# Unread identity products in TensorE's waits around a cross attention

### Which function is being tuned?

```python
x = x + _L0_xattn_ref(_layernorm(x), ctx_1024, ...)   # pooled context makes a 3x3 kernel per head; convolved scores
x = x + _L0_attn_ref(_layernorm(x), ...)              # linear attention, sigmoid features, gate
x = x + _L0_ffn_ref(_layernorm(x), ...)               # 16 experts, top 2, and a shared one
x = x + _L1_xattn_ref(_layernorm(x), ctx_1024, ctx_1024, ...)  # softmax attention over 12,544 rows, 16 heads
x = x + _L1_attn_ref(_layernorm(x), ...)              # retention: decay mask, group norm, gate, gelu branch
x = x + _L1_ffn_ref(_layernorm(x), ...)               # low rank: U1, V1, gelu, U2, V2
```

### What does the change do?

A helper issues `count` products of the 128x128 identity with 256 columns of the constants, in float32, into a bank that nothing reads at that time. It is called 46 times over from the end of the convolution to the queries, and 47 times over behind the cross attention, each time ahead of a wait of TensorE. Nothing else is changed.

```diff
+            def spare(to, count):
+
+                for _ in range(count):
+                    nc.tensor.matmul(bank[:, to, 0:2 * P], ident, const[:, 0:2 * P], start=True, stop=True)
...
             turn_prob(2)
+            spare(7, 1)
             apply_prob(2)
+            spare(7, 1)
             turn_prob(3)
+            spare(7, 1)
             pe_s.done(apply_prob(3), "pv0")
+            spare(7, 1)
             dve_s.wait(pe, "o0")
...
             pe_s.done(last, "o0_t")
+            spare(7, 1)
             dve_s.wait(pe, "o0T")
...
+            spare(7, 5)
             turn("xn2", xn, "xn2_t")
+            spare(7, 1)
             dve_s.wait(pe, "xT2")
...
             pe_s.done(last, "qkvh1")
+            spare(7, 5)
             act_s.wait(pe, "kq1")
...
             pe_s.done(last, "kv1")
+            spare(7, 2)
             dve_s.wait(pe, "kv_blocks")
...
             pe_s.done(last, "num_den")
+            spare(7, 12)
             turn("gated1", att1, "gated1_t", at=7)
+            spare(6, 1)
             dve_s.wait(pe, "gT")
...
+            spare(6, 5)
             turn("xn3", xn, "xn3_t")
+            spare(6, 1)
             dve_s.wait(pe, "xT3")
...
+            spare(7, 5)
             turn("xn4", xn, "xn4_t")
+            spare(7, 1)
             dve_s.wait(pe, "xT4")
...
             pe_s.done(last, "q4")
+            spare(7, 3)
             dve_s.wait(pe, "q4_parts")
...
+            spare(7, 8)
             turn("xn5", xn, "xn5_t")
+            spare(7, 5)
             pe.wait_ge(ld_l1, 64)
...
             pe_s.done(last, "ff5")
+            spare(7, 1)
             dve_s.wait(pe, "rot")
...
             pe_s.done(last, "rot_t")
+            spare(7, 6)
             dve_s.wait(pe, "k_blocks5")
...
             pe_s.done(last, "y5")
+            spare(7, 15)
             turn("y5n", y, "y5_t")
+            spare(7, 1)
             dve_s.wait(pe, "yT")
...
+            spare(7, 6)
             turn("xn6", xn, "xn6_t")
+            spare(7, 1)
             dve_s.wait(pe, "xT6")
...
             pe_s.done(last, "h6")
+            spare(7, 4)
             act_s.wait(pe, "hT")
```

### Where does the old version spend its time?

How to read it: one execution, slowest core, us unless ns; L and a number is a source line. 1 busy time by engine, 2 the same in 40 slices (tenths; PEclk the granted TensorE clock), 3 DMA queues, 4 the chain that set the end, 5 groups by cost and what they waited for, 6 DMA issues and landing times. The chain is left out here.

```text
span 925.6 us, 18760 instructions
## 1 busy us (share of the span) xinstructions
PE 810.5 (88%) x7638; PEld 602.7 (65%) x7638; DVE 642.5 (69%) x1085; ACT 510.8 (55%) x729; POOL 103.6 (11%) x102
## 2 busy tenths in 40 slices
PE   3999999999999999558749669999999999999655
PEld 2677667666767676348339537777777777776344
DVE  3667698787887878762234485888888888876341
ACT  1776786967869687512111114677677767775010
POOL 1322323132231312000001000000000000000010
PEclk9999999999999999878558855999999999999676
DMA  3276554575547553329493433789869888520000
GB/s 106 86 207 183 145 163 124 178 183 146 172 109 212 133 169 127 59 102 376 71 171 119 110 108 78 171 191 193 165 166 210 172 181 199 134 94 2 0 1 6
DMA packets 67465, 127.76 MB, mean 138 GB/s; under 512 B 10858, under 2 KB 38508, under 8 KB 66606
## 3 DMA queue, kind: packets, MB, share of 16 engines
q1 hardware_dynamic: 67380, 126.57, 53.1%
HBM read 86.97 MB, written 39.57 MB: 137 GB/s over the span
## 5 line engine op out<-in xcount | busy, mean ns | idle before, releaser
L1772 DVE TENSOR_REDUCE unit_max<-bank 128x1 f32<-128x512 f32 (+1 forms) x390 | 238.4, 655 | 41.5 <-PE bank L956 38.0
L1300 ACT ACTIVATE prob<-bank 128x1024 f32<-128x1024 f32 (+1 forms) x208 | 192.3, 973 | 89.4 <-PE bank L980 89.2
L980 PEld LDWEIGHTS bank<-q_stack,k_stack 49*128 49x128 f32 x1568 | 107.7, 197 | 16.0 <-ACT q_stack L1292 7.4
L956 PE MATMUL bank<-k_stack,q_stack 49*128 49x512 f32 (+1 forms) x416 | 107.2, 511 | 11.4 <-DVE unit_max L1768 5.7
L996 PE MATMUL bank<-prob,vals 128*32 128x128 f32 x3136 | 113.4, 283 | 0.2 <-issue 0.2
L980 PE MATMUL bank<-q_stack,k_stack 49*128 49x128 f32 x1568 | 107.7, 276 | 3.7 <-ACT q_stack L1292 3.4
L996 PEld LDWEIGHTS bank<-prob,vals 128*32 128x32 f32 x3136 | 83.8, 112 | 24.9 <-issue 20.4
L709 PE MATMUL bank<-eh,hw 128*128 128x512 f32 (+1 forms) x200 | 92.3, 584 | 0.9 <-DVE logits L1489 0.9
L680 PE MATMUL bank<-hc_high,w_high 128*128 128x512 f32 (+1 forms) x200 | 80.9, 406 | 8.4 <-ACT hc_high L1148 7.4
L1479 DVE SCALAR_TENSOR_TENSOR normed<-bank,b_centered,rstd_wide 128x512 f32<-128x512 f32 (+1 forms) x100 | 67.4, 728 | 20.1 <-ACT rstd_wide L1175 20.1
L1161 ACT ACTIVATE eh<-normed,hw 128x512 f32<-128x512 f32 (+1 forms) x100 | 80.1, 804 | 0.0
(11 more groups left out here) (307 smaller groups left out, 1155.4 us busy)
## 6 DMA issues: line engine op xcount, KB each, us to landing
k_stack<-k_scratch SPq DMA_DIRECT2D x288, 96.0 KB, 4.7
vals<-v_scratch SPq DMA_DIRECT2D x16, 833.0 KB, 5.3
v_scratch<-vst SPq DMA_DIRECT2D x12, 1088.0 KB, 10.1
hc_raw<-in_ctx_t SPq DMA_DIRECT2D x24, 512.0 KB, 4.1
k_scratch<-k_high SPq DMA_DIRECT2D x24, 512.0 KB, 5.0
k_scratch<-k_low SPq DMA_DIRECT2D x24, 512.0 KB, 5.9
k_stack<-k_scratch SPq DMA_DIRECT2D x96, 104.0 KB, 3.7
w_ffn<-in_l SPq DMA_DIRECT2D x4, 1920.0 KB, 15.5
```

Source lines behind the costliest of these rows:

```text
L956: last = nc.tensor.matmul(bank[:, at, 0:hi - lo], q_stack[half_rows[half], s, :], k_stack[s % NKB][half_rows[half], lo:hi], start=True, st ...
L980: last = nc.tensor.matmul(bank[:, at + half, t * T:(t + 1) * T], k_stack[s % NKB][half_rows[half], k * P:(k + 1) * P], q_stack[half_rows[h ...
L1300: A(prob[:, e % NPB, :, 0:width], bank[:, at:at + 2, 0:width], ACT.Exp).then_inc(c_exp, 1)
L1772: V.tensor_reduce(unit_max[:, s % 2, u, half:half + 1], bank[:, at[half], 0:width], AX_X, ALU.max, negate=True).then_inc(c_red, 1)
```

### What were the times without the change?

| | |
|---|---|
| median of 3 executions | 922.49 us (921.63 to 923.22) |
| the profiled execution's own time | 927.35 us |
| its span | 925.6 us |
| TensorE products busy | 810.5 us, 88% of the span |
| VectorE busy | 642.5 us, 69% |
| ScalarE busy | 510.8 us, 55% |
| granted TensorE clock, mean | 0.909 of full speed |

### What was expected?

Bound, where changed, by a serial chain in which TensorE waits on other engines at a mostly low clock. Gains of 16.9 and 8.6 us make 25.5, less 4, about 21.5 us, giving 901 us (892 to 911).

### Did it help?

The edit saved 2.7% of the run time.

The changed kernel took 897.29 us (median of 4 executions, 896.8 to 901.11), the kernel before 922.86 us in the same comparison (921.63 to 924.49). The ratio is 0.9731, 95% interval 0.9700 to 0.9762: 25.6 us faster. The profiled execution was the longest of the four, 901.11 us with a span of 899.3 us; the profiled execution of before, 927.35 us with a span of 925.6 us, lay above its median in the same way.

The account below looks back on a forecast made before the run.

Parts of the forecast that it names:

- real products on the path would take about half: In the short serial stretches, a high clock halves real products' time; two 256-column ones take 2.08 us there, four 1.89 warm.
- The sum: Busy time times missing clock share: 16.9 us ahead of the cross attention, 8.6 in two windows behind, 25.5 us together.
- 4 us were taken off: Deducted for omitted last-part windows (a few us more), products hidden behind other engines and clock falls, leaving about 21.5 us.
- the cross attention would run as before: The cross attention gets no unread product, so its time should stay unchanged.
- the counts are cut to their waits and the added work costs little: In TensorE's waits, unread products cost about 0.45 us each warm; fifteen take 6.8 us in a 7.28 us wait.
- a fall where products have only 16 columns: The clock probably still falls once or twice, above all at 16-column products; covered within the 4 us deduction.
- The other side: Clock stays low, unread products take about 1 us each, chain grows some 20 us to about 942; slower had chance 0.05.

### Why the prediction came out right, and the step in it that missed

The prediction was 901 us (892 to 911), faster with a chance of 0.93. Measured were 897.29 us against 922.86 us.

The main cause is the granted clock of TensorE in the short serial stages. It rose from 0.73 to 0.97 between the convolution and the queries, which then took 96.59 instead of 111.68 us, and from 0.66 to 0.91 behind the cross attention, 59.47 instead of 67.97 us. With the same 93 instructions cut to 2 columns each, the clock stayed at 0.73 and 0.67 and the kernel took 925.41 us, beside 925.72 us of the kernel before on the same chip. So it is the clock, not that TensorE has something at hand when a wait ends. With the unread products ahead of the cross attention alone that stretch took 96.30 us and the last part stayed at 67.99 us; with those behind it alone the last part took 58.28 us and the stretch ahead stayed at 111.75 us. Each stretch earns its own part. The times of these two kernels, 14.45 and 8.07 us under the median of the kernel before, scatter too much to show that the parts add up to the whole.

- **That real products on the path would take about half: right.** Two 256-column products behind gT went from 2.08 to 1.13 us, and the block from the first product on the normed x to the last query product of the linear attention from 10.95 us (454.96 to 465.91) to 5.81 us (451.00 to 456.81).
- **The sum: right in its direction, low by 4.1 us, and close in part by luck.** Busy time times the missing share of the clock gave 16.9 us in three windows ahead of the cross attention; 15.1 us were measured. Behind it the term was 8.6 us for two windows and a few more for the rest; 8.5 us were measured in the profiled execution and 9.7 us in the one with only those products. The two together are 23.6 us, near the 25.5 us of the windows taken. But the same product over the two whole stretches is 84.80 x 0.27 + 39.71 x 0.34 = 36.4 us, of which 12.8 us did not come. Windows holding 10.9 us of it were left out of the sum, put at a few us, and 4 us were taken off: what was left out happens to be about as large as what did not come. The rest of the difference of the spans, 26.3 us, is 1.3 us ahead of the change and 1.4 us in the cross attention, in code that the change doesn't touch. The three other executions took about 4 us less than the profiled one; no trace shows where.
- **That the cross attention would run as before: right.** 326.68 us became 325.28 us, and it took 325.58 us with the products ahead of it alone.
- **That the counts are cut to their waits and the added work costs little: this is the step that missed.** It was priced at 0.45 us per unread product, the price at the high clock. Fifteen ahead of the transpose of the retention's gated result were to take 6.8 us in a wait of 7.28 us; they took 8.41 us, and the transpose behind them started 0.8 us late. Eight ahead of the transpose of the projection's normed result took 5.85 us in a wait that had been 3.91 us, 1.7 us late. The price holds at the high clock, where twelve took 5.35 us; but the clock fell to 0.50 ahead of the eight and within the fifteen, and at 0.50 five took 4.64 us, in the kernel with the two counts cut. The prediction did expect a fall where products have only 16 columns, and took it for a loss in the real work, not in the price of the unread products. With only the unread products behind the cross attention the clock held at the eight, which took 3.72 us, and fell ahead of the fifteen, which took 9.13 us. The loss is about 2.5 us of the profiled execution. With the two counts cut from 8 and 15 to 5 and 11 the last part was 2.1 us shorter in the one trace, but the kernel took 900.73 us, at the same ratio of 0.9731, so whether that loss can be had back isn't shown.
- **The other side, that the clock stays low and the unread products run at 1 us each: not seen** over a whole stretch, where the clock was 0.97 and 0.91; in single waits it was, as with the five that took 4.64 us.

### What carries over to other kernels?

In a serial chain of small products, read the granted clock beside TensorE's busy time, stage by stage. Busy time times the missing share of the clock was an upper estimate of the gain here: 36.4 us over the two stretches, of which 23.6 us came. Unread products in the waits can bring it in, if they sit where TensorE waits anyway. Their count has to be set by the price at the clock that is granted at that place, which differs from one execution to the next.

### What was not expected of the hardware?

TensorE's busy share didn't tell the clock: with the 2-column products it was busy for 100.77 of 111.81 us ahead of the cross attention at a granted clock of 0.73, and with only the full ones of the last part for 51.74 of 58.28 us there at 0.94. Both are about nine tenths.

The clock falls at the start of the cross attention in every kernel here, even where TensorE came to it at the high one. In the kernel after, one of its first 512-column products took 0.49 us, at 517.60 us, and another of the same shape 0.79 us, at 520.99 us. By windows of that kernel:

```profile
514.55:534.55 20.00, 11.11 (x39) 4.35 (x40) 18.04 (x20) 2.38 (x4) 0.00 (x0) 0.64 0.75 166
534.55:554.55 20.00, 19.22 (x200) 15.43 (x202) 11.62 (x19) 9.97 (x11) 0.00 (x0) 0.50 0.28 65
554.55:564.55 10.00, 9.74 (x142) 7.64 (x140) 5.84 (x12) 4.73 (x7) 0.00 (x0) 0.68 0.39 83
564.55:574.55 10.00, 10.00 (x195) 7.95 (x197) 9.10 (x15) 7.14 (x9) 0.00 (x0) 1.00 0.84 199
```

In the second row TensorE is busy for 19.22 of 20 us at 0.50, and the clock rises only later. With the products behind the cross attention alone the clock was at 1.00 from 40 to 50 us behind the first product of the maxima, where the five other traces have 0.57 to 0.68, and the cross attention took 322.13 us, 3 to 5 us less than in those. That the earlier rise is the reason is argued from these rows, not tried.
